# A four-layer graph and expert kernel: first pairs combined before the last shared gate, first tiles projected one at a time

## The edit

VectorE combines the pairs of tile 0 ahead of the gate of shared tile 15, and does the shared adds of tiles 13 to 15 between the token rows of tiles 1 to 3. ScalarE and TensorE treat tiles 0 to 2 one at a time: transposes, copy and projection of one tile before the next tile's transposes. The products down of tiles 13, 14 and 15 go to banks 7, 3 and 6 in place of 4, 5 and 0, and TensorE waits for 13 shared adds before the first tile, for 15 before the projection of the second, and for 16 after the transposes of the fourth.

```diff
+        downs = {11: bank[0], 12: bank[1], 13: bank[7], 14: bank[3], 15: bank[6]}
...
+            def sqrt_mid(t):
+                act.wait_ge(s["stats_ready"], 1 + NT + t + 1)
+                act.activation(rstd[:, t:t + 1], mv[:, t, 1:2], ACT.Sqrt, bias=eps_sb[:, 0:1]).then_inc(s["rstd_ready"], 1)
+
+            def copy_mid(t):
+                copy_T(NT + t, t, t % 2, False)
+
             act.wait_ge(s["x1_zeroed"], 16 * (NT + 1))
-            for t in range(NT + 4):
+            for t in range(2):
+                sqrt_mid(t)
+                normalise_mid(t)
+                copy_mid(t)
+            sqrt_mid(2)
+            keep_proj(0)
+            normalise_mid(2)
+            sqrt_mid(3)
+            copy_mid(2)
+            normalise_mid(3)
+            keep_proj(1)
+            sqrt_mid(4)
+            normalise_mid(4)
+            copy_mid(3)
+            sqrt_mid(5)
+            for t in range(6, NT + 4):
                 if 0 <= t - 4 < NT:
                     keep_proj(t - 4)
                 if 0 <= t - 1 < NT:
                     normalise_mid(t - 1)
                 if t < NT:
-                    act.wait_ge(s["stats_ready"], 1 + NT + t + 1)
-                    act.activation(rstd[:, t:t + 1], mv[:, t, 1:2], ACT.Sqrt, bias=eps_sb[:, 0:1]).then_inc(s["rstd_ready"], 1)
+                    sqrt_mid(t)
                 if 0 <= t - 2 < NT:
                     copy_T(NT + t - 2, t - 2, (t - 2) % 2, False)
...
             shared_gate(14, late[3], 0, 2)
-            shared_add(13, 13, bank[4])
-            shared_gate(15, late[0], 1, 2)
-            for t in range(NT):
-                if t == 1:
-                    shared_add(14, 14, bank[5])
-                if t == 2:
-                    shared_add(15, 15, bank[0])
-                    dve.wait_ge(s["shared_added"], NT)
+            def token_rows(t, between=None):
                 combine(t, 0)
-                if t >= 1:
-                    scales(t - 1)
+                if between is not None:
+                    scales(between)
                 dve.wait_ge(back_used, TOPK * t + 1)
                 combine(t, 1)
                 dve.wait_ge(back_used, TOPK * t + 2)
                 link(dve.bn_stats(st6[:, t, :], xs[:, t, :]))
                 dve.bn_aggr(mv[:, t, :], st6[:, t, :]).then_inc(s["stats_ready"], 1)
+
+            token_rows(0)
+            shared_gate(15, late[0], 1, 2)
+            scales(0)
+            for t in range(1, 4):
+                token_rows(t)
+                shared_add(12 + t, 12 + t, downs[12 + t])
+                scales(t)
+            dve.wait_ge(s["shared_added"], NT)
+            token_rows(4)
+            for t in range(5, NT):
+                token_rows(t, t - 1)
             scales(NT - 1)
...
-            shared_down(13, 1, bank[4], 2)
-            shared_down(14, 0, bank[5], 2)
-            shared_down(15, 1, bank[0], 4)
+            shared_down(13, 1, downs[13], 4)
+            shared_down(14, 0, downs[14], 4)
+            shared_down(15, 1, downs[15], 4)
             pe.wait_ge(s["gnn_in"], 1)
             pe.wait_ge(s["shared_gated"], NT)
-            pe.wait_ge(s["shared_added"], NT)
+            pe.wait_ge(s["shared_added"], 13)
...
-            for t in range(NT + 3):
+            for t in range(4):
+                transposes(NT + t, t % 2, xn_t[:, t % 2, :])
+                if t == 1:
+                    pe.wait_ge(s["shared_added"], 15)
+                if t < 3:
+                    project(t)
+            pe.wait_ge(s["shared_added"], NT)
+            spread_left(0)
+            for t in range(4, NT + 3):
                 if t < NT:
                     transposes(NT + t, t % 2, xn_t[:, t % 2, :])
                 if 0 <= t - 1 < NT:
```

More of the change, by code:

```diff
@@ L1174, in _ @@
             shared_gate(12, late[1], 0, 2)
-            shared_add(11, 11, bank[0])
+            shared_add(11, 11, downs[11])
             shared_gate(13, late[2], 1, 2)
-            shared_add(12, 12, bank[1])
+            shared_add(12, 12, downs[12])
             shared_gate(14, late[3], 0, 2)
-            shared_add(13, 13, bank[4])
-            shared_gate(15, late[0], 1, 2)
-            for t in range(NT):
-                if t == 1:
-                    shared_add(14, 14, bank[5])
-                if t == 2:
-                    shared_add(15, 15, bank[0])
-                    dve.wait_ge(s["shared_added"], NT)
+            def token_rows(t, between=None):
                 combine(t, 0)
-                if t >= 1:
-                    scales(t - 1)
+                if between is not None:
+                    scales(between)
                 dve.wait_ge(back_used, TOPK * t + 1)
@@ L1628, in _ @@
                 shared_hidden(n, n, late[n - 11], 4)
-            shared_down(11, 1, bank[0], 2)
+            shared_down(11, 1, downs[11], 2)
             shared_hidden(14, 14, late[3], 4)
-            shared_down(12, 0, bank[1], 2)
+            shared_down(12, 0, downs[12], 2)
             shared_hidden(15, 15, late[0], 4)
-            shared_down(13, 1, bank[4], 2)
-            shared_down(14, 0, bank[5], 2)
-            shared_down(15, 1, bank[0], 4)
+            shared_down(13, 1, downs[13], 4)
+            shared_down(14, 0, downs[14], 4)
+            shared_down(15, 1, downs[15], 4)
             pe.wait_ge(s["gnn_in"], 1)
             pe.wait_ge(s["shared_gated"], NT)
-            pe.wait_ge(s["shared_added"], NT)
+            pe.wait_ge(s["shared_added"], 13)
             def project(t):
```

## The computation

```python
def reference(x, adj, ...):
    x = x + _L0_gnn_ref(_layernorm(x), adj)
    # second layer: 64 experts, two for each row, and a shared expert
    xf = _layernorm(x)
    routed = (y_pairs.reshape(-1, 2, d) * top_scores[..., None]).sum(axis=1)
    shared = silu(xf @ sw1) * (xf @ sw3) @ sw2
    x = x + shared + routed
    # third layer: attention over the graph, on the normalised rows
    xn = _layernorm(x)
    h = xn @ W_sa                      # beside it xn @ W_gcnb and the scores' columns
    e = where(adj != 0, exp(-leaky_relu(s_left[:, None] + s_right[None, :], 0.01)), 0)
    x_a = (e / (e.sum(axis=1) + 1e-5)) @ h
    ...
    x = x + sigmoid(attn_a * x_a + attn_b * x_b)
    # fourth layer: 8 experts, two for each row
    x = x + _L1_ffn_ref(_layernorm(x)[None], ...)[0]
```

## Where the time went without the edit

| What | Value |
|---|---|
| Time, median of 3 runs | 702.63 us (702.08 to 703.57) |
| Profiled execution: its own time | 703.41 us |
| Profiled execution: span of the records | 701.6 us |
| Busy: TensorE (PE) / VectorE (DVE) / ScalarE (ACT) | 92% / 70% / 47% of the span |
| Chain that ended last: PE / DVE / issue / ACT | 69% / 13% / 5% / 2% of the span |

### Profiler output for the unedited kernel

One profiled execution on the slowest core, in us unless ns is written; L12 is line 12 of the kernel. 1 busy time (PEld: TensorE's weight loads), 2 busy tenths in 40 slices (PEclk: granted clock), 3 DMA queues, 4 the chain that ended last, 5 costly groups with the idle time before them and its releaser, 6 DMA issues.

```text
span 701.6 us, 15247 instructions
## 1 busy us (share of the span) xinstructions
PE 647.4 (92%) x3993; PEld 567.5 (81%) x3994; DVE 488.2 (70%) x1334; ACT 333.2 (47%) x698; POOL 331.7 (47%) x514
## 2 busy tenths in 40 slices
PE   3998999999999999979999999999999998899970
PEld 3877888888899999868888888888888887688860
DVE  5777888876554545567488778767787654666678
ACT  5945655512333333237634443444344437487860
POOL 2005688885465566600000355554475525655551
PEclk9999999999999999989999999999999999999995
DMA  9999988992699999482083122322223016443357
GB/s 338 239 306 344 320 260 274 395 383 73 185 329 311 289 303 309 140 287 74 2 300 119 61 77 83 128 83 83 76 83 127 23 38 202 123 124 113 89 172 244
DMA packets 61021, 131.66 MB, mean 188 GB/s; under 512 B 9283, under 2 KB 39255, under 8 KB 54566
## 3 DMA queue, kind: packets, MB, share of 16 engines
q1 hardware_dynamic: 48694, 107.88, 47.2%
q0 software_dynamic: 8016, 16.83, 6.7%
q10 hardware_dynamic: 4256, 6.29, 2.6%
HBM read 88.76 MB, written 45.22 MB: 191 GB/s over the span
## 4 chain that ended last, share of the span: by engine, by line
PE 69%; DVE 13%; issue 5%; POOL 4%; DMA 4%; SPq 3%; ACT 2%; ACTq 1%; DVEq 0%; POOLq 0%
PE bank L1681 14%; PE bank L1676 13%; PE bank L1576 8%; PE bank L1434 6%; PE bank L1595 4%; PE bank L1739 4%; PE bank L1750 3%; PE bank L1570 2%; DMA w_sb<-in_adjb 2%; PE banks L1511 2%; PE bank L1647 2%; PE bank L1649 2%; SPq L316 2%; DVE xs L1401 2%; POOL pick_k L483 2%
## 5 line engine op out<-in xcount | busy, mean ns | idle before, releaser
L472 POOL COPY mx<-mxr 128x2 f32 (+1 forms) x29 | 27.7, 955 | 221.5 <-DVE ixr L936 221.4
L1681 PE MATMUL bank<-rowsP,inc_buf 128*128 128x257 f32 x512 | 116.5, 380 | 0.0
L1676 PE MATMUL bank<-rowsQ,adj_buf 128*128 128x258 f32 x512 | 115.0, 382 | 0.0
L1434 PE MATMUL bank<-rowsP,inc_buf 128*128 128x257 f32 x480 | 110.6, 382 | 0.0
L1676 PEld LDWEIGHTS bank<-rowsQ,adj_buf 128*128 128x128 f32 x512 | 95.6, 189 | 13.8
L1681 PEld LDWEIGHTS bank<-rowsP,inc_buf 128*128 128x128 f32 x512 | 95.7, 190 | 13.5 <-issue 0.2
L1434 PEld LDWEIGHTS bank<-rowsP,inc_buf 128*128 128x128 f32 x480 | 88.8, 190 | 11.5
L497 POOL DMA_INDIRECT x_dram<-xio,slot x64 | 65.3, 1020 | 30.8 <-issue 22.2
L525 POOL DMA_INDIRECT pairs_dram<-slbc,idx_t x64 | 60.1, 940 | 41.0 <-DVE slbc L1084 26.7
L579 POOL DMA_INDIRECT pairs_dram<-slbc,idx_t x39 | 39.7, 1017 | 30.7 <-POOL idx_t L572 12.0
L762 ACT ACTIVATE negs<-negs 128x2048 f32<-128x2048 f32 x16 | 30.6, 1911 | 39.9 <-DVE negs L1281 39.9
(11 more groups left out here) (256 smaller groups left out, 1393.5 us busy)
## 6 DMA issues: line engine op xcount, KB each, us to landing
adj_buf<-in_adjb SPq DMA_DIRECT2D x24, 1024.0 KB, 4.8
x_dram<-rowsQ SPq DMA_DIRECT2D x16, 1028.0 KB, 16.0
wm<-in_moe SPq DMA_DIRECT2D x32, 384.0 KB, 3.9
w_sb<-in_moe SPq DMA_DIRECT2D x32, 384.0 KB, 5.1
w_sb<-in_adjb SPq DMA_DIRECT2D x8, 1024.0 KB, 9.7
x_dram<-rowsQ SPq DMA_DIRECT2D x8, 771.0 KB, 15.3
xio<-x_dram SPq DMA_DIRECT2D x64, 96.4 KB, 4.6
adj_buf<-x_dram SPq DMA_DIRECT2D x39, 128.5 KB, 2.4
```

The costliest lines, as they stand in the source:

```text
L1434: last = pe.matmul(bank[2 + half][:, 0:D + 1], inc_buf[:, half, j * P:(j + 1) * P], rowsP[:, j, 0:D + 1], start=(j == 0), stop=(j == NT - 1))
L1676: last = pe.matmul(bank[2 + half][:, 0:DA], adj_buf[:, half, j * P:(j + 1) * P], rowsQ[:, j, 0:DA], start=(j == 0), stop=(j == NT - 1))
L1681: last = pe.matmul(bank[half][:, 0:D + 1], inc_buf[:, half, j * P:(j + 1) * P], rowsP[:, j, 0:D + 1], start=(j == 0), stop=(j == NT - 1))
```

## On the chip

Faster: a run takes 0.56% less time than it did.

| Kernel | Time, median | Lowest to highest | Ratio to before, 95% interval |
|---|---|---|---|
| before | 703.47 us of 5 runs | 702.08 to 703.57 | |
| with the change | 699.08 us of 5 runs | 698.42 to 700.16 | 0.9944 (0.9929 to 0.9959) |
| with the change, run again later | 699.02 us of 4 runs | 698.41 to 699.62 | 0.9944 (0.9928 to 0.9961) |

By the ratio the kernel became 0.56% faster, about 3.9 us (2.9 to 5.0 by the interval); the two medians of the first runs lie 4.39 us apart. The profiled execution after took 698.42 us, its span is 696.6 us.

A forecast was written before the change was run, and what follows sets the result against it. It took no engine as full at the change, with TensorE full after the first projection. The 2.4 us gained at the fifth projection, a little less for lost clock, gave 702.6 - 2.3 = 700.3 us, range 699.1 to 702.1.

The forecast's parts named there:

- The first transposes come 3.0 us earlier: Start of the middle stage: VectorE fills its 1.44 us wait with the first tile's combination; first transposes near 308.7, not 311.66.
- ScalarE's table load: Ahead of the first tile's normalisation: ScalarE must still load its table, so normalisation comes at about 308.0, after statistics at 306.5.
- The fifth projection then waits for VectorE's statistics of tile 6: Middle stage: statistics at about 321.0, then square root and copy (0.7 us); fifth projection at 321.7 instead of 324.13, gain 2.4 us.
- A little is lost for clock: Whole forecast: a little taken off the 2.4 us sum for lost clock, leaving 2.3 us.
- its rival on the slower side: First four projections: gaps hold the clock low, 3.9 us each, fifth near 328.6, about 707 us; slower was given 0.07.
- the clock of 0.51 in the first projection: First projection before the change, 313.9 to 317.8: TensorE fills it at granted clock 0.51, afterwards it is full at 1.00.
- The stage after it is merely moved: Behind the middle stage: TensorE keeps pace from the fifth projection on, and the following stage only shifts.

## Looking back

### Why the prediction had the way right and the size too small

**The main cause is TensorE's clock.** The middle stage, from the start of the last shared hidden product to the start of the attention's first exponents, took 45.87 us in the profile before and 42.93 in the profile after, 2.94 us less. Filling TensorE's gap in the kernel before with 46 small products, and nothing else, brought the stage to 44.03 us: 1.84 of the 2.94 us are the clock, and the other 1.10, by difference, the order of the work. Before the change TensorE was idle for 3.02 us between the last shared product and the first transposes of the stage; the granted clock fell from 1.00 to 0.50 within that gap, and the first projection took 3.82 us in place of 2.02. The change leaves no gap over 1 us in that stretch, and the clock stays at 1.00. The Trainium skill, in "TensorE: Matmul & The Clock Gate", Part 1, says that "the default state is throttled, and activity releases the throttle"; these traces agree, with 0.50 after the 3.02 us and 1.00 again once TensorE had been at work from 313.93 to about 317.7.

Undoing either of two parts of the change let the clock fall again in the profile and lost 2.84 us (VectorE gating shared tile 15 ahead of the first pairs again) or 2.53 us (ScalarE and TensorE working two tiles ahead again, as before the change). With the resulting gaps filled, 1.64 and 2.25 us of these came back, and the ratio of the times to the kernel before went from 0.9984 to 0.9961 and from 0.9973 to 0.9947, which is the same way, though the 95% intervals overlap a little. For the kernel before, the filling shows in the profile alone: over ten runs its time was 704.64 us, a ratio of 0.9992 (0.9974 to 1.0009), which is no gain clear of the noise.

**The first transposes come 3.0 us earlier, since VectorE uses its wait and TensorE no longer waits for the last shared add.** This held: 8.11 us after the last shared hidden product before, 5.08 after, 3.03 us less. ScalarE's table load was rightly seen as the next limit. In the kernel after, the load takes 1.28 us (from 305.03); a square root of a constant (306.32) and that of the first tile follow it directly. The Trainium skill's page "ScalarE: Activation LUTs", section "What ACT_TABLE_LOAD costs", gives about 1283 ns for the load, which this trace shows; the page's total of about 2.66 us for a switch is not seen, since here 1.32 us lie between the end of the last tanh (305.00) and the next activation (306.32). Here the measurement decides.

**The fifth projection then waits for VectorE's statistics of tile 6, and so gains only 2.4 us.** This is the step that failed, in its size. The wait was the right one: the chain of the kernel after shows the aggregation of the statistics of tiles 4, 5 and 6 and then ScalarE's copy and the product.

```profile
315.72 0.18 DVE mv L1209
...
317.53 0.18 DVE mv L1209
...
319.33 0.19 DVE mv L1209
...
319.75 0.37 ACT xT_t L634
...
320.17 1.13 PE bank L1674 x4
```

VectorE needs 1.81 us per tile here. The prediction had 2.0: from near 317 for tile 4 to 321.0 for tile 6, on the axis of the kernel before. The trace before had 1.8 too, from tile 2 to tile 4, where VectorE did not wait:

```profile
313.10 0.18 DVE L1194 BATCH_NORM_AGGREGATE mv<-st 128x2 f32<-128x6 f32 x1
...
314.89 0.18 DVE L1194 BATCH_NORM_AGGREGATE mv<-st 128x2 f32<-128x6 f32 x1
...
316.70 0.18 DVE L1194 BATCH_NORM_AGGREGATE mv<-st 128x2 f32<-128x6 f32 x1
```

On the axis of the kernel before, 0.75 us later than the trace after, the statistics of tile 4 end at 316.65 and those of tile 6 at 320.27, and the fifth projection starts at 320.92 in place of the 321.7 predicted: 3.21 us earlier than before, not 2.4. The sixth follows 2.34 us behind the fifth, not 2.07 as before: the fifth's first four products took 1.13 us behind a wait of 0.24 us, where without a wait they took 0.87. That takes 0.27 us back, and 2.94 us of the stage remain.

In time the prediction had 2.3 us less than 702.6, and the ratio says 3.9 us less. About 0.6 us of the difference lie in the stage (2.94 against 2.3); about 1 us lies outside it, which the prediction did not reckon with. That the median of 699.08 us stands at the very bottom of the stated range (699.1 to 702.1) is therefore no proof of the sum.

**A little is lost for clock.** The prediction took 0.1 us off for it, and its rival on the slower side was that single projections with gaps between them would keep the clock low, for some 707 us. Neither came: the clock was 1.00 in both profiles of the change. Nor did any run show gaps between single projections keeping the clock low: with the gate put back ahead of the first pairs, tiles one at a time had a slow first projection (3.57 us), behind the idle time ahead of the first transposes, but behind it the clock was 1.00 from 316.51 on, with the changed kernel's gaps of 0.47 to 0.74 us. That one slow projection went on to ScalarE and VectorE, and the stage of that profile was 45.77 us, nearly that of the kernel before. The prediction reckoned by when each tile would be ready, and so came near the stage's gain without saying where most of it comes from: it named the clock of 0.51 in the first projection, but did not count its release as a gain.

**The stage after it is merely moved.** This held: from the first exponents to the product that ranks the rows of tile 15 for the last layer's experts, all eight profiles (before, after and those of the variants) take 247.4 to 247.6 us.

**What stays open.** By the ratio the kernel gained 3.9 us and by the profiles the stage gained 2.94, which lies at the edge of the interval (2.9 to 5.0). About 1 us may lie outside the stage. From that ranking product to the end of the span, where no instruction changed, it took 104.69 us in the profile before, 103.29 and 103.21 in the two of the change, and 104.0 to 105.0 in the five others. The two profiles show where most of this difference lies: in the last layer TensorE starts again behind an idle time of 2.80 and 2.75 us, and in the windows from that start to the start of the next such product the clock was 0.65 before,

```profile
607.52:612.39 4.87, 4.87 (x22) 3.26 (x23) 3.12 (x12) 0.71 (x2) 2.85 (x6) 0.65 0.19 67
```

and 1.00 after:

```profile
603.87:607.16 3.29, 3.29 (x22) 2.57 (x23) 2.89 (x12) 0.71 (x2) 2.20 (x3) 1.00 0.15 53
```

These are 1.58 us for the same 22 instructions of TensorE. Whether the change has any hand in it wasn't tried. Also open is how often the clock falls in each variant, as each has one profile (the change two): the times of the filled kernel before (701.88 to 706.86 us) and of the kernel with the gate first (702.33 to 706.15) spread wider than those of the change (698.42 to 700.16), with mean clocks from 0.977 to 0.984 in both. And the moved shared adds, the banks and the lower counts of shared adds that TensorE waits for stayed as changed in both undone kernels, so what each gives by itself isn't known.

### What to carry to other kernels

Where a stage that TensorE bounds begins behind a gap of some microseconds, look at the granted clock in the windows right behind the gap: part of the gap's price is paid after it. To test that cheaply, fill the gap with products whose sums nobody reads; but here an order that gives TensorE real work early was better, since with the gap filled the kernel before still spread over 5.0 us from run to run and the change over 1.7 us. An order in which every engine waits for one tile gains only as long as each link is fast: there a slow product comes back to VectorE through the square root that stands behind its copy. It did so in the order of before too, where VectorE waited 1.90 us for a square root behind the slow projection:

```profile
319.15 0.16 DVE L1168 RECIPROCAL rstd<-rstd 128x1 f32<-128x1 f32 x1 [1.90 <-ACT rstd L751]
```

In both orders the stage lost about what the projection itself did: 1.84 us for a projection 1.81 us longer (3.82 against 2.01, filled) in the order of before, 1.64 us for one 1.55 us longer (3.57 against 2.02) with tiles one at a time.

### What the runs showed of the hardware that was not expected

The clock's fall is not a fixed price of a gap. With the gate put back, TensorE's idle times of 1.98 us ahead of the first transposes and 0.47 us behind them were followed by 0.55 in the first projection. Yet in the last layer of every kernel here TensorE idles for 2.67 to 2.96 us before the same product, and of eight profiles three kept the clock at 1.00 there, while four had it slow in that product. The kernel before, in TensorE's timeline:

```profile
607.52 1.80 PE L1750 MATMUL bank<-w_sb,g_t 128*128 x4 [2.80 <-DVE slbc L1372]
```

The kernel with the change, run again, in the same view:

```profile
604.67 1.13 PE L1785 MATMUL bank<-w_sb,g_t 128*128 x4 [2.96 <-DVE slbc L1399]
```

The longer idle time was the one without a loss. In the eighth profile, that of the change with tiles two ahead, the product itself ran fast after 2.91 us of idle time, but the clock fell right behind it, and from this product to the next of its kind 4.86 us passed, as in the slow ones (4.83 to 4.92; 3.29 where the clock held):

```profile
608.92:610.05 1.13, 1.13 (x5) 0.77 (x5) 1.06 (x4) 0.71 (x2) 0.59 (x1) 1.00 0.07 24
610.05:613.78 3.73, 3.73 (x18) 3.04 (x18) 1.94 (x9) 0.00 (x0) 2.61 (x5) 0.54 0.21 73
```

The Trainium skill says in the same Part 1 of "TensorE: Matmul & The Clock Gate" that how many products run slow at the start of one and the same kernel is "run-variable"; these restarts, in the middle of a kernel, vary from profile to profile too, with the same instructions around them. So a single profile may show a fall that another run of the same kernel does not have, though no kernel here has two profiles that differ. The mean granted clock that comes with every run gives a hint of it, but not of the place: the profile of the filled kernel before has 0.984 with the fall in the last layer, that of the change 0.986 without.
